# Layer 0 of a four-layer graph kernel: another order for the loads of adjacency rows 3 to 5

**Profile.** The page is one execution under the profiler, slowest core; times in us unless marked ns, Lnnn a source line. Parts: engine busy times, 40 slices in busy tenths (PEclk is TensorE's granted clock), DMA queues, the critical chain, the costliest instruction groups (busy, mean ns, idle before and its releaser), DMA issues.

```text
span 502.0 us, 9448 instructions
## 1 busy us (share of the span) xinstructions
PE 479.8 (96%) x3258; PEld 444.2 (88%) x3258; DVE 344.5 (69%) x668; ACT 247.0 (49%) x371; POOL 133.7 (27%) x279
## 2 busy tenths in 40 slices
PE   2889999999999999999999999999999999999994
PEld 1788999999888999999979889999889999988993
DVE  2678888799898888988455565555666455566553
ACT  3567776768555765665434333343423334342331
POOL 1221211035165465565410111101111110111112
PEclk9999999999999999999999999999999999999999
DMA  8999999990336244344202210222221122221101
GB/s 282 368 389 387 382 384 395 419 362 1 104 149 234 102 167 166 95 161 167 85 0 85 86 63 33 95 95 94 94 58 59 71 94 94 94 94 26 78 3 35
DMA packets 27313, 77.20 MB, mean 154 GB/s; under 512 B 1936, under 2 KB 18576, under 8 KB 20368
## 3 DMA queue, kind: packets, MB, share of 16 engines
q1 hardware_dynamic: 26432, 75.12, 41.4%
q10 hardware_dynamic: 848, 1.64, 0.9%
HBM read 74.66 MB, written 2.10 MB: 153 GB/s over the span
## 4 chain that ended last, share of the span: by engine, by line
PE 87%; DMA 6%; DVE 2%; issue 1%; SPq 1%; POOL 1%; ACT 1%; POOLq 0%; DVEq 0%
PE psum L1386 13%; PE psum L1547 6%; PE psum L1548 6%; PE psum L1549 6%; PE psum L1446 6%; PE psum L1447 6%; PE psum L1448 6%; PE psum L1535 6%; DMA column_pairs<-adjT_dram 5%; PE psum L1321 3%; PE psum L1325 3%; PE psum L1323 3%; PE psum L1570 3%; PE psum L1382 2%; PE psum L1384 2%; PE psum L1383 2%
## 5 line engine op out<-in xcount | busy, mean ns | idle before, releaser
L810 ACT ACTIVATE part_hi<-psum 128x512 fp32r<-128x512 f32 x64 | 36.7, 598 | 87.1 <-PE psum L1535 86.6
L1547 PE MATMUL psum<-opA_hi,part_hi 128*128 128x256 f32 x256 | 75.6, 295 | 0.3 <-DVE ysum L1112 0.3
L1386 PE MATMUL psum<-X,incidences 128*128 128x256 f32 x320 | 74.7, 379 | 0.1
L1549 PE MATMUL psum<-opA_hi,part_lo 128*128 128x256 f32 x256 | 72.3, 283 | 0.0
L1548 PE MATMUL psum<-opA_lo,part_hi 128*128 128x256 f32 x256 | 72.3, 283 | 0.0
L1386 PEld LDWEIGHTS psum<-X,incidences 128*128 128x128 f32 x320 | 58.2, 190 | 7.0 <-ACT X L694 0.5
L1321 PE MATMUL psum<-opA_hi,keyT_hi 128*128 128x256 f32 x192 | 57.2, 298 | 3.9 <-DVE opA_lo L897 3.9
L1446 PE MATMUL psum<-keyT_hi,q_hi 128*128 128x512 f32 x128 | 54.4, 425 | 0.0
L1325 PE MATMUL psum<-opA_hi,keyT_lo 128*128 128x256 f32 x192 | 54.4, 283 | 0.0
L1323 PE MATMUL psum<-opA_lo,keyT_hi 128*128 128x256 f32 x192 | 54.3, 283 | 0.0
L1447 PE MATMUL psum<-keyT_lo,q_hi 128*128 128x512 f32 x128 | 50.4, 394 | 0.0
(11 more groups left out here) (203 smaller groups left out, 1193.2 us busy)
## 6 DMA issues: line engine op xcount, KB each, us to landing
raw<-adjT_dram SPq DMA_DIRECT2D x16, 1024.0 KB, 4.8
raw<-adj_dram SPq DMA_DIRECT2D x16, 1024.0 KB, 4.8
column_pairs<-adjT_dram SPq DMA_DIRECT2D x7, 1536.0 KB, 12.7
X<-adj_dram SPq DMA_DIRECT2D x8, 1024.0 KB, 12.3
incidences<-adj_dram SPq DMA_DIRECT2D x8, 1024.0 KB, 12.9
X<-adjT_dram SPq DMA_DIRECT2D x2, 1024.0 KB, 11.0
X<-x_dram SPq DMA_DIRECT2D x2, 1024.0 KB, 11.2
incidences<-adjT_dram SPq DMA_DIRECT2D x2, 1024.0 KB, 9.0
```

What stands on the lines that cost most here:

```text
L1386: last = nc.tensor.matmul(acc_weighted[s], inc[s][:, j * P:(j + 1) * P], X[:, j, :], start=j == 0, stop=j == TILES - 1)
L1547: nc.tensor.matmul(attended, hi, opA_hi[:, j, :], start=j == 0, stop=False)
L1549: last = nc.tensor.matmul(attended, lo, opA_hi[:, j, :], start=False, stop=j == TILES - 1)
```

**Timings so far.**

| what | value |
|---|---|
| time, median of three | 504.15 us |
| profiled execution, its own time | 503.85 us |
| span of the profiled execution | 502.0 us |
| TensorE busy (matmul) | 479.8 us, 96% of the span |
| VectorE busy | 344.5 us, 69% |
| ScalarE busy | 247.0 us, 49% |
| DMA traffic in the first eight of 40 slices | 282, 368, 389, 387, 382, 384, 395, 419 GB/s |
| ScalarE, sum of one row tile | 1.91 us and 0.19 us for reading the sum |
| VectorE, count of one row tile | 2.28 us |
| split of one column block | 1.49 us on ScalarE, 1.76 us on VectorE |
| scaled operand, low part, VectorE | 0.48 us |

**Task.**

```python
deg = jnp.sum(adj, axis=1)
dinv = (deg + 1.0) ** (-0.5)
aug = dinv[:, None] * (adj + jnp.eye(n)) * dinv[None, :]
x = _layernorm(x + jax.nn.relu(aug @ x @ weight), axis=-1)
# L1: hypergraph convolution with adj; L2: attention with adj added twice
# to the scores; L3: eight-head attention masked by adj
```

**Patch.** Row tiles 3 and 4 and the transposed x of group 2 change places with the second column pair. SyncE now waits until the first column pair (col_in[1]) has landed before it issues rows 3 and 4, and until the second (col_in[0]) has landed before it issues row 5. The third column pair then goes ahead of row 6 and of the transposed x of group 3. From the fourth pair on, the order is the old one.

```diff
             transposed_rows(1)
-            for p in range(1, TILES // 2):
-                rows(2 * p)
+            rows(2)
+            column_pair(1)
+            transposed_rows(2)
+            column_pair(2)
+            sp.wait_ge(col_in[1], 16)
+            rows(3)
+            rows(4)
+            sp.wait_ge(col_in[0], 16)
+            rows(5)
+            for p in range(3, TILES // 2):
+                if p > 3:
+                    rows(2 * p)
                 column_pair(p)
+                if p == 3:
+                    rows(2 * p)
+                    transposed_rows(3)
                 rows(2 * p + 1)
-                if p in (1, 2, 4):
-                    transposed_rows({1: 2, 2: 3, 4: 4}[p])
+                if p == 4:
+                    transposed_rows(4)
```

**Effect.** New time over old: 1.0073, so slower.

| | before | after |
|---|---|---|
| time, median of ten runs | 504.59 us | 507.88 us (506.26 to 510.88) |
| ratio, 95% interval | | 1.0073 (1.0059 to 1.0088) |
| span of the profiled execution | 502.0 us | 507.4 us |
| start of block 6 on TensorE | 50.50 us | 55.97 us |

The changed kernel is slower by 3.3 us. The profiled executions lie 5.4 us apart, and all of that is there by the start of block 6: 55.97 - 50.50 = 5.47 us. The profiled execution of the changed kernel took 509.25 us, 1.4 over its median. (After has no wait at block 6, so its start is worked out: inside block 6 before, the four matmuls of L1314 at 52.16 come 1.66 us after the start at 50.50; after, their counterpart of L1327 is at 57.63.)

The account below looks back on a forecast made before the run. TensorE, busy 96% of the span, was taken as the bound, so time moves with block 6's start: 37.2 + 3 x 5.18 = 52.7 against 50.5, +2.2 us or somewhat less; predicted 506.0 us, range 503.4 to 507.8.

Parts of the forecast that it names:

- The first pair lands at 23.60 either way, so block 2 does not move: Layer 0, block 2: the first column pair lands at 23.60 us either way, so block 2 still starts at 27.9.
- Row 3 lands behind the second pair, at about 31.4: Load queue: row 3, issued only at 23.6 us, lies behind the second pair (about 28.8) and lands at 31.4.
- Block 3 is ready at about 37.2 and waits 4 us; the waits at blocks 4 and 6 vanish; block 6 starts 2.2 us later: Layer 0: block 3's operand, ready at 32.10 before, comes at about 37.2; new 4 us wait, block 6 2.2 us later.
- Blocks 3, 4 and 5 then take 5.18 us each: TensorE, layer 0: three blocks at 5.18 us from 37.2 end at 52.7, where block 6 started at 50.5 before.
- The faster side: Loads share engines more: row 3 by 27.5 us, waits at blocks 4 and 6 vanish, about 502 us; chance 0.09.
- the empty queue: Load queue: the third pair, issued late (36.8 us) into an empty queue, lands about 42.8, in time.

**Why the prediction was right in direction and short in size.**

The prediction was 506.0 us, with a range of 503.4 to 507.8; the kernel took 507.88 us against 504.59 before, just above the range. It put 0.56 on a time within 0.5% and 0.35 on slower by more than that; it came out 0.7% slower. The forecast rise was 1.85 us, from the 504.15 us of three runs; the measured one is 3.29 us. So 0.44 of the 1.88 us that are missing is the kernel before itself, and 1.44 us is the effect of the change.

**The main cause of the outcome** is that TensorE stands idle at block 3 of layer 0's 16 blocks, waiting for adjacency row 3, and runs at half its clock for some microseconds behind that wait. The change issues the row behind the second column pair and only when the first pair has landed, so that it lands at 31.97 us. In the profiled execution TensorE is idle for 4.28 us, where it had no wait before. Two runs bear this out: with no transfer moved, but TensorE held for 4.55 us at block 3, the kernel took 508.46 us (503.89 before), so such a wait is enough; with rows 3, 4 and 5 back in their old order without the waits, and of the change only the third pair's earlier place kept, it took 504.26 us (504.14 before), so the loss lies with those three rows. Row 3 is the first of them and not the only one: with row 3 alone put back the kernel took 506.06 us (503.89 before), as block 4 then waited 2.55 us for row 4. Whether row 3 would be late by its place alone, without the wait in front of it, no run shows.

Step by step:

- *The first pair lands at 23.60 either way, so block 2 does not move.* Right: row 3's issue, which waits for that landing, was at 23.65, and block 2 started at 28.02 instead of 27.98.
- *Row 3 lands behind the second pair, at about 31.4, as transfers run nearly first in, first out.* Right: 31.97. The Trainium skill says in "DMA: Bandwidth & Descriptors", section "Queues, rings and completion order", that each DMA engine takes up the descriptors of a ring in their order, though completion is not first in, first out for the engine that issues; the 8.32 us that row 3 took behind the second pair agree with the first half.
- *Block 3 is ready at about 37.2 and waits 4 us; the waits at blocks 4 and 6 vanish; block 6 starts 2.2 us later.* Right in mechanism and nearly in size: the operand's instruction ran from 37.08 to 37.56, the wait was 4.28 us, and no wait followed before 120 us. The third pair, forecast for 42.8, landed at 44.1 us and still in time. In an execution of the changed kernel whose clock stayed full, because unread matmuls filled the wait, block 6 started 2.4 us late and the span was 2.4 us longer.
- *Blocks 3, 4 and 5 then take 5.18 us each.* This is the step that failed. In the profiled execution of the changed kernel the granted clock, as a share of full speed, was 0.50 behind the wait, the lower of its two levels, until some way into the stretch from 42 to 44 us; matmuls were 0.21 us apart instead of 0.12, and the three blocks took 18.27 us instead of 15.54. That is 2.73 us which the sum did not have; in a second profiled execution of the same kernel, which took 508.02 us, it is 1.60 us. The prediction named a 4 us idle stretch, and took the block time behind it from rows in which TensorE had been busy. The Trainium skill, in "TensorE: Matmul & The Clock Gate", section "What's actually happening", puts it as "the default state is throttled, and activity releases the throttle"; the trace agrees, with 0.50 behind the idle stretch and 1.00 once the matmuls had run for a while.

How much of the measured 3.3 us is clock is known only roughly. Where no landing interferes it is cleanest: TensorE held at block 3 in the kernel before cost 4.57 us, and 2.57 us with the wait filled by unread matmuls, so by the medians the half clock is worth about 2 us there; the two profiled executions lie 1.2 us apart. In the changed kernel itself a net wait of 2.4 us, by which block 6 was late at full clock, leaves 0.9 us of the 3.3 for it, or 1.4 us of the 3.8 in a second set of runs; the execution of 508.02 us from that set shows 2.67 us of net wait and 1.60 of half clock. But filling the wait there took only 0.74 us off the median, inside the intervals. A kernel with filler in the wait at block 2 too took 508.02 us against 503.98 before and was no faster; in its profiled execution the clock was full and row 3 landed 0.8 us later. How the median splits between half clock and scatter of the landings stays open. The mean clock per execution points towards a cost of the half clock: among the first ten runs of the changed kernel the three at 0.995 or more took 506.26 to 507.60 us, the other seven, at 0.990 or less, 507.58 to 510.88.

The faster side that the prediction named, row 3 in time by 27.5 us because transfers in flight share the engines, did not occur.

A step that the prediction had right without seeing what it meant is the empty queue. It said that the third pair would be issued into an empty queue; the traffic fell to 41 GB/s from 36 to 38 us. It cost nothing in the changed kernel. With rows 3 and 4 put back and row 5 alone held, SyncE, the engine that issues the loads, issued nothing from 19.64 to 35.01 us and the kernel took 507.43 us (503.98 before). With the wait in front of row 5 taken out as well it took 504.26 us (504.14 before). There the empty queue, with a late third pair and late rows 5 and 6, was the loss.

**What to carry to other kernels.**

When two inputs that TensorE needs come through one queue, bringing one forward delays the other: here the second pair landed 5.8 us sooner (29.45 instead of 35.25) and row 3 5.9 us later (31.97 instead of 26.1). Ask which of the two has the longer work behind its landing (here the row, with a sum, two splits and an operand, 5.1 us from landing to the last instruction's start). A wait written into the program of the engine that issues the loads holds back every transfer behind it, not only the one it is meant for: in front of row 5 alone it cost 3.3 us. And a new idle stretch on TensorE has two prices: its length, less the later waits that it takes away (the 4.28 us came to 2.74 here), and what the matmuls behind it lose at the half clock, less whatever of that falls into the next wait; here the second was 1.60 and 2.73 us in two executions, so it is better put into the range than into one number.

**What the runs showed of the hardware that was not expected.**

A wait of the same length does not always bring the half clock. Behind the wait of 2.1 us at block 2 the clock stayed at 1.00 in the profiled executions of the kernel before (2.08 us) and of the changed kernel (2.13 us), and in four others (2.06 to 2.14 us), and fell to 0.50 in those of the changed kernel run again (2.14 us), of the kernel with rows 3 and 4 put back (2.09 us) and of that with all three put back (2.07 us). So the same wait costs a different amount in different executions, and one profile doesn't price it. In the last of these the stretches were

```profile
28.00:30.00 2.00, 2.00 (x14) 0.84 1.00 372
30.00:32.00 2.00, 2.00 (x8) 0.50 1.13 355
32.00:34.00 2.00, 2.00 (x16) 0.81 1.09 377
```

and its profiled execution took 504.42 us, hardly over its median of 504.26: part of the dip was absorbed by a wait at block 4 that had been there before anyway (1.07 us before, 0.21 us here). The longer waits without filler, of 2.55 to 4.55 us at block 3 or 4, were followed by the half clock in all four profiled executions that had one.
